# Half-sized weight folds, grouped value products and one row transfer a block in an attention and MLP kernel on eight cores

## The chip, the cores and the metric

One Trainium2 chip, all 8 cores, one launch. Each core takes one of the 8 sequences, and no data passes between cores. The metric is the device time in microseconds of the slowest core.

## The reference

Each sequence has 1024 tokens of 256 features, float32. The layer computes:

```
x   = layernorm(hidden) * g1 + b1
Q, K, V = x . U . V' + bias          16 heads of 16, U is 256x48 and V' 48x16 a head
attn = softmax(causal(Q K^T / 4)) V
h   = hidden + (attn . out_U . out_V + out_b)          rank 192
y   = h + gelu(layernorm(h)*g2+b2 . fc1_U . fc1_V + fc1_b) . fc2_U . fc2_V + fc2_b   rank 128, width 1024
z   = layernorm(hidden + y)
out = layernorm(z + fp8 product(z, kernel) + bias)      both operands rounded to float8_e4m3
```

Scores are made of bfloat16 parts: each of q and k is split in three (high, middle, low) and six of the nine products are stacked along the contraction.

## The kernel before

**Order.** `schedule()` (lines 143 to 382) is a planner that runs on the host. Each step has an engine, a cost in ns, a rank, and the steps that it waits for. Of the first open step of every stage it takes the engine that can start soonest, and on it the step of lowest rank among those that can start within PATIENCE of that. Arrival times of the loads are constants (ARRIVE), and the other transfers share one modelled ring (TRANSFER), free at time 0 (line 294). The result is one static order for each engine (`run`, line 579) and a PSUM bank for each product. Where the planner sees TensorE idle for over 300 ns in the head or tail, it puts filler there: products of zeros (line 857), as many as fit the planned gap.

**Folds.** q_fold, k_fold and v_fold (864 KB each) hold U and a block form of V'. Stage `fold` (line 876) multiplies them out for all 16 heads in 16 products, VectorE copies the result (line 1053), `fold_t` transposes it, ScalarE copies it to wq, wk, wv (line 750). `fold_o` does the same for the output weights (wo).

**Queries and keys.** The sequence has two halves (hf), the heads two halves (f). x is normalised, transposed (`x1_t`), and `qk` (line 906) makes q (w=0) or k (w=1) for one hf and f, 512 columns. ScalarE writes the high part (line 767), VectorE the rest (line 1123) and the middle part (line 1126), GpSimd the low part (line 692). SP writes the three parts to scratch in HBM (`place`, line 622, 384 KB) and, when q and k of a half of heads have landed, reads them back (`fetch`, line 632) for one group of four heads in six transfers of 48, 32 or 16 rows in a row, 768 KB together, to `slots`: 96 rows a head, q against k. `v` (line 915) makes the values, and VectorE adds their bias (line 1131).

**Attention.** Queries are in chunks of 512, 256, 128 and 128; a block is a chunk and a group of four heads, 16 in all. For each block: `max` multiplies queries by keys (line 934) and VectorE reduces the row maxima (lines 1147, 1150); GpSimd splits them into three bfloat16 parts (`max_parts`, lines 723 to 730); `max_rows` transposes them, ScalarE copies them (line 774), and SP writes them as rows 96 to 98 of the queries, one transfer a head (line 642), against rows of ones in the keys. `scores` (line 955) then gives scores less the maximum, with 99 rows, ScalarE takes exp (line 786), and `values` (line 971) multiplies by the values in four column tiles of 17 at a time, one step for each 128 keys: 4, 6, 7 and 8 steps a block. 

**MLP and the rest** of a chunk are stages `ctx_t` to `ln4_apply`, placed between later blocks; `add_biases` (line 694, GpSimd) adds out_b and fc2_b ahead of them, `ffn_w` (line 1055) rounds the last weights. SP's program is, in order: the loads (lines 607 to 615), then place, fetch, max_place and store as planned. ScalarE's queue carries `columns` and `rows` (line 740).

## Time and profile before

| | |
|---|---|
| three runs, median | 266.16 us (264.9 to 291.83) |
| the profiled execution | 265.07 us |
| its span, slowest core (core 0) | 263.0 us |
| spans of the other seven | 257.0 to 261.1 us |
| first half of x landed | 8.3 us |
| first scores on TensorE (line 955) | 63.58 us |
| passes over 512 columns that split q or k (lines 767, 1123, 692) | 0.69, 0.75, 1.2 us |
| fold of the output weights on TensorE | 32.9 to 35.4 us |
| first add_biases on GpSimd | 51.0 us |
| filler on TensorE (line 857), all | 31.9 us |

Times of the trace count from the first instruction of core 0. A product's busy time overlaps the next one's, so the distance between two starts tells more of its cost than its length. "SPq" is SP's queue issuing a transfer; a transfer's time runs from issue to landing. One ring of 16 engines serves all of SP's transfers.

### The profile page before, as it was taken

To read this page: it belongs to the slowest core of one execution; us is meant where nothing else is said; L and a number is where in the kernel's file an instruction comes from. 1 tells how busy PE (TensorE), PEld (TensorE's weight loads), DVE (VectorE), ACT (ScalarE), POOL (GpSimd) and SP (SyncE) were. 2 spreads that over 40 slices of the span, in tenths; PEclk is the share of its full clock that TensorE was granted. 3 is DMA by queue.
4 is the path that set the end of the run, shared out by engine and by line. 5 is a ranking of instruction groups with operands and counts; after the bars stand their busy time and mean duration, and the time that the engine had idled before them with its cause. 6 is when DMAs were issued, how large, how long until landed. Compare 5 with 4: busy or idle time off the path is not lost.

```text
span 263.0 us, 6793 instructions; the slowest of 8 cores (257.0 to 263.0 us)
## 1 busy us (share of the span) xinstructions
PE 245.9 (94%) x2449; PEld 153.2 (58%) x2449; DVE 175.6 (67%) x551; ACT 140.0 (53%) x296; POOL 79.1 (30%) x146
## 2 busy tenths in 40 slices
PE   7899999997999999998999999989899899999981
PEld 7876566454343544574644444457666566778870
DVE  0516686898488888968644339878988763514884
ACT  0132332201547867674877616675897747894511
POOL 1393323288410010015011003286411111151501
PEclk9999999998699999999999999999999999999996
DMA  5996069896833930000000000000001000000011
GB/s 88 261 222 189 29 174 194 188 172 140 151 123 90 217 141 1 3 0 3 1 2 1 0 3 1 3 2 3 3 4 80 4 0 3 3 5 0 2 42 40
DMA packets 8065, 17.03 MB, mean 65 GB/s; under 512 B 1568, under 2 KB 5248, under 8 KB 7616
## 3 DMA queue, kind: packets, MB, share of 16 engines
q1 hardware_dynamic: 7744, 16.19, 26.5%
q10 hardware_dynamic: 288, 0.40, 0.6%
q8 instruction: 20, 0.33, 0.5%
q14 instruction: 13, 0.11, 0.2%
HBM read 12.30 MB, written 4.19 MB: 63 GB/s over the span
## 4 chain that ended last, share of the span: by engine, by line
PE 71%; DVE 9%; DMA 8%; issue 4%; POOL 3%; ACT 2%; SPq 2%; POOLq 0%; DVEq 0%; ACTq 0%
PE bank L955 14%; PE bank L971 13%; PE bank L934 12%; PE bank L1015 6%; PE bank L1021 5%; PE bank L873 5%; PE bank L989 5%; PE bank L857 4%; DMA x<-hidden 3%; PE bank L958 3%; DMA slots<-scratch 3%; PE bank L911 2%; DVE trash L1150 2%; PE bank L1008 1%; DVE st L1092 1%
## 5 line engine op out<-in xcount | busy, mean ns | idle before, releaser
L786 ACT ACTIVATE probs<-bank 128x512 f32<-128x512 f32 (+3 forms) x172 | 84.6, 528 | 34.5 <-PE bank L958 22.9
L1150 DVE CUSTOM_DVE_ANT_0 trash<-bank,mask 128x128 bf16<-128x128 f32 (+3 forms) x128 | 58.9, 485 | 26.5 <-PE bank L934 25.9
L955 PE MATMUL bank<-slots 99*128 99x128 bf16 (+3 forms) x400 | 59.0, 247 | 2.9 <-DMA slots<-m_rows 1.4
L934 PE MATMUL bank<-slots 96*128 96x512 bf16 (+1 forms) x192 | 52.8, 335 | 2.1 <-DVE mx_hi L1150 0.7
L955 PEld LDWEIGHTS bank<-slots 99*128 99x128 bf16 x400 | 30.5, 98 | 34.3 <-ACT probs L786 21.0
L1147 DVE TENSOR_REDUCE mx<-bank 128x1 f32<-128x512 f32 x64 | 44.0, 687 | 6.0 <-PE bank L934 5.4
L971 PE MATMUL bank<-probs,vs 128*17 128x128 f32 (+3 forms) x800 | 45.3, 326 | 0.0
L723 POOL TENSOR_SCALAR m_part<-mx 128x4 bf16<-128x4 f32 (+2 forms) x16 | 4.3, 268 | 101.6 <-DVE mx L1158 86.7
L857 PE MATMUL bank<-warm_zero 128*128 128x128 bf16 x461 | 31.9, 227 | 1.6 <-DVE bank L1048 1.6
L857 PEld LDWEIGHTS bank<-warm_zero 128*128 128x128 bf16 x461 | 29.4, 103 | 2.6 <-DVE bank L1048 1.6
L934 PEld LDWEIGHTS bank<-slots 96*128 96x128 bf16 x192 | 17.7, 99 | 18.3 <-DVE mx L1150 4.7
L971 PEld LDWEIGHTS bank<-probs,vs 128*17 128x17 f32 x800 | 16.2, 96 | 13.7 <-issue 7.3
L958 PE MATMUL bank<-mask_t,ident_b 128*128 128x128 bf16 x128 | 23.9, 224 | 0.0
L683 POOL TENSOR_TENSOR rstd<-var_eps,half_neg 128x1 f32<-128x1 f32 (+2 forms) x14 | 11.0, 783 | 33.4 <-DVE var_eps L1104 32.8
L1015 PE MATMUL bank<-early_p,fc_w 128*128 128x128 f32 (+2 forms) x64 | 16.5, 388 | 0.6 <-ACT early_u L821 0.5
L1021 PE MATMUL bank<-early_u,fc_w 128*128 128x128 f32 (+2 forms) x64 | 16.8, 390 | 0.0
L821 ACT ACTIVATE early_u<-bank,cols 128x128 f32<-128x128 f32 (+2 forms) x32 | 13.6, 475 | 4.9 <-PE bank L1015 4.8
L767 ACT ACTIVATE early_p<-bank,cols 128x512 bf16<-128x512 f32 x8 | 5.5, 687 | 19.0 <-PE bank L911 12.7
L692 POOL TENSOR_TENSOR early_p<-qk_rest,early_p 128x512 bf16<-128x512 f32 x8 | 9.6, 1207 | 15.9 <-DVE early_p L1126 15.9
L958 PEld LDWEIGHTS bank<-mask_t,ident_b 128*128 128x128 bf16 x128 | 12.8, 100 | 2.1 <-issue 0.8
L774 ACT ACTIVATE m_rows<-bank 12x128 bf16<-12x128 bf16 (+2 forms) x16 | 5.8, 365 | 14.4 <-PE bank L873 14.4
L1015 PEld LDWEIGHTS bank<-early_p,fc_w 128*128 128x128 f32 x64 | 9.4, 190 | 4.8 <-ACT early_u L821 2.9
(111 smaller groups left out, 306.3 us busy)
## 6 DMA issues: line engine op xcount, KB each, us to landing
scratch<-early_p SPq DMA_DIRECT2D x8, 384.0 KB, 3.4
slots<-scratch SPq DMA_DIRECT2D x16, 192.0 KB, 5.1
slots<-scratch SPq DMA_DIRECT2D x16, 128.0 KB, 5.6
fc_w<-fc SPq DMA_DIRECT2D x1, 1280.0 KB, 8.0
x<-hidden SPq DMA_DIRECT2D x2, 512.0 KB, 13.2
slots<-scratch SPq DMA_DIRECT2D x16, 64.0 KB, 5.9
early_u<-q_fold SPq DMA_DIRECT2D x1, 864.0 KB, 12.1
early_u<-k_fold SPq DMA_DIRECT2D x1, 864.0 KB, 16.2
```

Source lines behind the costliest of these rows:

```text
L786: act.activation(p[:, u * at_once:(u + 1) * at_once, lo:w], ps[:, :, lo:w], ACT.Exp, scale=SCALE).then_inc(exp_done, 1)
L821: act.activation(hid(c)[:, f, :], psum("fc1_v", c, f)[:, 0:w], ACT.Gelu_apprx_tanh, bias=fc1b[:, f:f + 1]).then_inc(gelu_ok, 1)
L857: pe.matmul(bank[PO][:, 0:P], warm_zero[:, :], warm_zero[:, :], start=True, stop=True)
L873: last = pe.transpose(dst[:, k * P:(k + 1) * P], src, idn[:, :])
L934: pe.matmul(dst[:, 0:k1 - k0], queries(slice(0, KS), g * HG + hh, i * P, P), keys(slice(0, KS), g * HG + hh, k0, k1 - k0), start=True, sto ...
L955: last = pe.matmul(dst[:, k * w + lo:(k + 1) * w], keys(slice(0, KM), h, j * P, P), queries(slice(0, KM), h, q0 + lo, w - lo), start=True, ...
L958: last = pe.matmul(dst[:, k * w + lo:k * w + lo + P], ident_b[:, :], mask_t[:, :], start=False, stop=True)
L971: last = pe.matmul(bank[po][32 * hh:32 * hh + DH + 1, lo:w], vs[:, j, g * HG + hh, :], p[:, hh, lo:w], start=(j == 0), stop=(j == key_step ...
L1015: pe.matmul(dst[:, 0:w], w1v[:, f * P:(f + 1) * P], u_mem[:, place_of(c)], start=True, stop=True).then_inc(hid_pe, 1)
L1021: last = pe.matmul(dst[:, 0:CHUNKS[c][1]], w2u[:, f, :], hid(c)[:, f, :], start=(f == 0), stop=(f == F - 1))
L1147: dve.tensor_reduce(dst, a[:, :], AX.X, ALU.max).then_inc(row_max, 1)
L1150: dve.tensor_tensor_reduce(trash[:, k % TRASH, 0:w], a[:, 0:w], mask[:, HALF - w:HALF], 1.0, 3.0 * NEG, ALU.add, ALU.max, dst).then_inc(ro ...
```

## The change

1. Weight folds of q and k are loaded and folded in halves of heads (f), in the order q0, k0, q1, k1, v, v; each half has its own copy, transpose and copy.
2. `values` takes 1, 2 or 4 key steps at a time for chunks of 512, 256 or 128 queries, all products of the group behind one another.
3. The bias of the values is no longer added to them. It is multiplied by wo (`bias_o`, two products) and added to out_b; the copy of v moves to ScalarE.
4. The middle parts of q and k are cast by ScalarE instead of VectorE.
5. The maxima's rows are 0 to 11 of the queries, all twelve under every head of the group, in one transfer a block; the keys hold, for each head of a group, ones in its three rows and zeros elsewhere. This pattern is made by GpSimd (`head_of`) and copied by two transfers. The parts start at row 16, and the contraction is 112 rows for the maxima and the scores. Rows 0 to 15 of the queries are zero before (filled by VectorE and GpSimd).
6. The fetched rows of the parts go to every second partition.
7. `rows` is stored for every partition and loaded by SP, behind x; the last bias travels with ffn_w.
8. The planner has new ranks, patience and transfer constants.

```diff
-KM = KS + MROWS
-SLOT_RUNS = ((0, 3), (3, 2), (5, 1))
+PAD = 16
+KM = PAD + KS
+SLOT_RUNS = ((0, 3, PAD), (3, 2, PAD + 1), (5, 1, PAD + 1 + 2 * 2 * DH))
+FOLDS = ((0, 0), (1, 0), (0, 1), (1, 1), (2, 0), (2, 1))
...
+VALUES_AT = {512: 1, 256: 2, 128: 4}
+
+
+def value_steps(c):
+
+    n, last = VALUES_AT[CHUNKS[c][1]], key_steps(c)
+    return [range(j, min(j + n, last)) for j in range(0, last, n)]
...
-PATIENCE = {"pe": 25.1, "act": 227.612, "dve": 240.143}
+PATIENCE = {"pe": 15.85, "act": 19.891, "dve": 347.574}
...
-ARRIVE = {"x0": 8000, "q": 14500, "k": 18800, "v": 22500, "x1": 24000, "out": 25500, "ffn": 25000}
-TRANSFER = {"place": (1250, 1900), "fetch": (4500, 2300), "max_place": (2100, 1350)}
-TILING = 75
+ARRIVE = {"x0": 8000, "q0": 10300, "k0": 12300, "q1": 14300, "k1": 16300, "v": 20200, "x1": 22000, "row": 23000, "ffn": 23600, "out": 24600}
+TRANSFER = {"place": (1250, 1900), "fetch": (3900, 2200), "max_place": (100, 1500)}
+TILING = 97
...
-                step("qk.rest", a, "dve", 1230, rank, [("qk.hi", a)] + ([pending["qk.lo"][k - 3]] if k > 2 else []))
-                step("qk.lo", a, "pool", 1200, rank, [("qk.rest", a)])
+                step("qk.rest", a, "dve", 620, rank, [("qk.hi", a)] + ([pending["qk.lo"][k - 3]] if k > 2 else []))
+                step("qk.mid", a, "act", 520, rank, [("qk.rest", a)])
+                step("qk.lo", a, "pool", 1200, rank, [("qk.mid", a)])
...
+            for f in range(2):
+                half = slice(f * FOLD_HALF, (f + 1) * FOLD_HALF)
+                sp.dma_start(fold_half[0, f], q_fold[:, half]).then_inc(loaded[f"q{f}"], 16)
+                sp.dma_start(fold_half[1, f], k_fold[:, half]).then_inc(loaded[f"k{f}"], 16)
             sp.dma_start(folds[2], v_fold).then_inc(loaded["v"], 16)
             sp.dma_start(x[:, TH:T, :], hidden[:, TH:T, :]).then_inc(x_loaded[1], 16)
+            sp.dma_start(row[:, :], rows).then_inc(loaded["row"], 16)
+            sp.dma_start(ffn_in[:, :, :], ffn_w).then_inc(loaded["ffn"], 16)
             sp.dma_start(out_w[0][:, :], out_a).then_inc(loaded["out"], 16)
             sp.dma_start(out_w[1][:, :], out_b).then_inc(loaded["out"], 16)
-            sp.dma_start(fb[:, 0, :], ffn_bias.partition_broadcast(P)).then_inc(loaded["ffn"], 16)
-            sp.dma_start(wf_raw[:, :, :], ffn_w).then_inc(loaded["ffn"], 16)
+
+            sp.wait_ge(head_ok, 3)
+            for hf in range(2):
+                sp.dma_start(slots[0:PAD, 1, hf, :, :].rearrange("p (g h) s -> p g (h s)", g=G),
+                             head_of[:, :, :].rearrange("p h s -> p (h s)").unsqueeze(1).broadcast_to([PAD, G, HG * HALF])).then_inc(heads_placed[hf], 16)
...
-                        sp.dma_start(slots[DH * r0:DH * (r0 + n), w, hf, g * HG:(g + 1) * HG, :].rearrange("p h s -> p (h s)"),
+                        sp.dma_start(slots[p0:p0 + 2 * DH * n:2, w, hf, g * HG:(g + 1) * HG, :].rearrange("p h s -> p (h s)"),
...
-                for hh in range(HG):
-                    sp.dma_start(queries(slice(KS, KM), g * HG + hh, q0, w), m_rows[MROWS * hh:MROWS * (hh + 1), b % 2, 0:w]).then_inc(m_placed[b], 16)
+                dst = slots[0:MROWS * HG, 0, q0 // HALF, g * HG:(g + 1) * HG, q0 % HALF:q0 % HALF + w]
+                sp.dma_start(dst, m_rows[:, b % 2:b % 2 + 1, 0:w].broadcast_to([MROWS * HG, HG, w])).then_inc(m_placed[b], 16)
...
+            pool.memset(head_of[:, :, :].bitcast(F32), ONES).then_inc(head_ok, 1)
+            pool.wait_ge(head_ok, 1)
+            pool.affine_select(out=head_of[:, :, :], in_=head_of[:, :, :], compare_op=ALU.is_ge, fill=0.0,
+                               base=0, pattern=[[-MROWS, HG], [0, HALF]], channel_multiplier=1).then_inc(head_ok, 1)
...
-                pool.memset(slots[KS:KM, 1, :, :, :].bitcast(F32), float(np.uint32(0x3F803F80).view(np.float32))).then_inc(ones_ok, 1)
+                pool.memset(slots[0:PAD, 0, 1, :, :].bitcast(F32), 0.0).then_inc(rows_ok, 1)
...
             def add_biases(t):
 
+                need(pool, bo_sb, 1)
...
-                act.dma_start(row[:, :], rows.partition_broadcast(P)).then_inc(loaded["row"], 16)
...
+            def v(pr):
+                need(act, v_pe, pr + 1)
+                act.activation(vs[:, 2 * pr:2 * pr + 2, :, 0:DH], psum("v", pr)[:, :].rearrange("p (t h e) -> p t h e", t=2, h=H),
+                               ACT.Copy).then_inc(v_sb, 1)
...
+            def qk_middle(hf, f, w):
+                k = th("qk.rest", hf, f, w)
+                need(act, qk_r, k)
+                act.activation(part_of(f, w, 1), qk_rest[:, (k - 1) % 2, :], ACT.Copy).then_inc(qk_mid, 1)
...
+            def fold(n, f):
+
+                dst = free_bank("fold", n, f)
+                pe.wait_ge(loaded[FOLD_LOADED[FOLDS.index((n, f))]], 16)
+                for k in range(PH // 2):
+                    last = pe.matmul(dst[2 * DH * k:2 * DH * (k + 1), 0:D], v_blk[n, f][:, k, :], ut[n, f][:, k, :], start=True, stop=True)
                 last.then_inc(wt_pe, 1)
...
+            def bias_o():
+
+                dst = free_bank("bias_o")
+                need(pe, wo_sb, 1)
+                pe.wait_ge(vb_ok, C)
+                for c in range(C):
+                    last = pe.matmul(dst[:, 0:D], vb_wide[:, c, :], wo[:, c, :], start=(c == 0), stop=(c == C - 1))
+                last.then_inc(bo_pe, 1)
...
                 if u == 0:
+                    pe.wait_ge(zero_rows_ok, 1)
+                    if halves(c) > 1:
+                        pe.wait_ge(rows_ok, 1)
                     for hf in range(halves(c)):
+                        pe.wait_ge(heads_placed[hf], 16)
                         pe.wait_ge(placed[hf][g], 16 * 2 * len(SLOT_RUNS))
...
+                for jj in group:
+                    lo, _ = diagonal(c, jj)
+                    p = prob(b, jj)
+                    for hh in range(HG):
+                        last = pe.matmul(bank[po][32 * hh:32 * hh + DH + 1, lo:w], vs[:, jj, g * HG + hh, :], p[:, hh, lo:w],
+                                         start=(jj == 0), stop=(jj == key_steps(c) - 1))
+                last.then_inc(pv_pe, len(group))
...
+            dve.memset(slots[0:PAD, 0, 0, :, :].bitcast(F32), 0.0).then_inc(zero_rows_ok, 1)
...
-                need(dve, qk_r, k)
-                dve.tensor_copy(part_of(f, w, 1), qk_rest[:, (k - 1) % 2, :]).then_inc(qk_mid, 1)
...
-                dve.tensor_tensor(vs[:, 2 * pr:2 * pr + 2, :, 0:DH], psum("v", pr)[:, :].rearrange("p (t h e) -> p t h e", t=2, h=H),
-                                  vb.to_broadcast([P, 2, H, DH]), ALU.add).then_inc(v_sb, 1)
+                dve.tensor_tensor(ob, psum("bias_o")[:, 0:D], ob, ALU.add).then_inc(bo_sb, 1)
```

## Rows read from the trace of the kernel before

**Rows 1.** The page, part 1: busy us, share of the span, instructions.

```profile
PE 245.9 (94%) x2449; PEld 153.2 (58%) x2449; DVE 175.6 (67%) x551; ACT 140.0 (53%) x296; POOL 79.1 (30%) x146
```

**Rows 2.** Windows: length; PE, PEld, DVE, ACT, POOL busy us; granted clock, DMA share, GB/s.

```profile
63.60:122.00 58.40, 57.28 (x475) 28.54 (x476) 44.72 (x160) 37.67 (x90) 11.70 (x34) 0.94 0.38 90
160.00:232.50 72.50, 69.77 (x917) 44.97 (x916) 53.45 (x155) 53.39 (x111) 24.09 (x47) 1.00 0.03 9
```

**Rows 3.** Windows, line 857 alone: PE and PEld busy us, then as in rows 2.

```profile
15.60:31.70 16.10, 5.31 (x83) 4.81 (x83) 1.00 0.55 139
44.30:63.60 19.30, 5.84 (x72) 4.76 (x72) 1.00 0.83 164
```

**Rows 4.** The chain of waits, in order of time: start, us, what.

```profile
26.41 1.97 PE bank L911 x4
...
31.75 3.17 DMA scratch<-early_p
...
37.16 7.08 DMA slots<-scratch
...
44.70 1.76 PE bank L922 x8
...
58.46 0.80 SPq L642
...
60.71 2.73 DMA slots<-m_rows
```

**Rows 5.** Windows, columns as in rows 2.

```profile
8.30:13.30 5.00, 3.98 (x72) 3.80 (x69) 3.80 (x13) 1.28 (x1) 2.65 (x7) 1.00 1.05 264
24.60:31.70 7.10, 7.08 (x39) 4.01 (x40) 5.04 (x18) 2.48 (x3) 2.28 (x2) 1.00 0.17 55
34.90:44.20 9.30, 9.30 (x34) 6.11 (x34) 6.37 (x11) 1.97 (x3) 1.37 (x2) 1.00 0.83 169
44.20:49.40 5.20, 5.05 (x22) 3.20 (x22) 3.98 (x16) 0.00 (x0) 1.16 (x1) 1.00 1.07 248
...
63.50:70.00 6.50, 6.27 (x29) 2.76 (x33) 3.17 (x13) 3.96 (x8) 4.66 (x9) 0.53 1.04 190
```

**Rows 6.** DMA issues at 1.64, 7.39 and 40.60 us: KB each, us to landing.

```profile
early_u<-k_fold SPq DMA_DIRECT2D x1, 864.0 KB, 16.2
...
wf_raw<-ffn_w SPq DMA_DIRECT2D x1, 128.0 KB, 17.2
...
scratch<-early_p SPq DMA_DIRECT2D x1, 384.0 KB, 8.8
```

**Rows 7.** Groups by line and shape: count, busy us, mean ns, idle before.

```profile
L786 ACT ACTIVATE probs<-bank 128x512 f32<-128x512 f32 x116 | 65.1, 597 | 21.1 <-PE bank L958 10.0 <-PE bank L955 5.7 <-PE bank L971 3.1
...
L1126 DVE CAST early_p<-qk_rest 128x512 bf16<-128x512 f32 x8 | 3.9, 483 | 0.3
...
L1131 DVE TENSOR_TENSOR vs<-bank,row 128x512 f32<-128x512 f32 x4 | 2.7, 687 | 0.5 <-PE bank L922 0.5
```

**Rows 8.** The timeline of GpSimd: start, us, what.

```profile
1.47 0.29 POOL L662 TENSOR_SCALAR_AFFINE_SELECT ident<-ident 128x128 f32<-128x128 f32 x1 [0.24 <-POOL ident_b L659]
...
13.29 6.95 POOL L676 MEMSET slots<- 3x8192 f32 x1
```

**Rows 9.** The timeline of TensorE around values steps (line 971): start, us, what.

```profile
172.48 0.63 PE L971 MATMUL bank<-probs,vs 128*17 128x128 f32 x16
173.04 0.45 PE L955 MATMUL bank<-slots 99*128 99x128 bf16 x5
...
176.30 0.39 PE L955 MATMUL bank<-slots 99*128 99x128 bf16 x4
176.62 0.41 PE L971 MATMUL bank<-probs,vs 128*17 128x128 f32 x8
176.97 0.40 PE L955 MATMUL bank<-slots 99*128 99x128 bf16 x4
177.20 0.33 PE L934 MATMUL bank<-slots 96*128 96x384 bf16 x1
```

More of the change, by code:

```diff
@@ L44 @@
 NEG = -1.0e30
+ONES = float(np.uint32(0x3F803F80).view(np.float32))
 SCALE = DH ** -0.5
@@ L249, in schedule @@
             step("add_biases", (t,), "pool", 1520, 10 * c * G + 20,
-                 [("v", (T // 2 - 1,)), ("qk", (1, 1, 1)), ("ln1_apply", (T - 1,)), ("x1_t", (1, C - 1))])
+                 [("bias_o.out", ()), ("v", (T // 2 - 1,)), ("qk", (1, 1, 1)), ("ln1_apply", (T - 1,)), ("x1_t", (1, C - 1))])
         for ch in range(C):
@@ L382, in schedule, with build @@
     return order, bank_of
-def build(nc, hidden, q_fold, k_fold, v_fold, out_a, out_b, fc, ffn_w, columns, rows, ffn_bias, scratch, out):
+def build(nc, hidden, q_fold, k_fold, v_fold, out_a, out_b, fc, ffn_w, columns, rows, scratch, out):
     ORDER, BANKS = schedule()
@@ L564, in build @@
         stored = [sem(f"stored{c}") for c in range(NC)]
-        read_by = {"fold.out": wt_sb, "fold_t.out": fold_sb, "fold_o.out": wo_sb, "x1_t.out": x1t_sb, "qk.rest": qk_r, "v.out": v_sb,
+        read_by = {"fold.out": wt_sb, "fold_t.out": fold_sb, "fold_o.out": wo_sb, "bias_o.out": bo_sb, "x1_t.out": x1t_sb, "qk.rest": qk_r, "v.out": v_sb,
                    "max.out": row_max, "max_rows.out": mt_sb, "exp": exp_done, "out_norm.out": ctx_ok, "ctx_t.out": ct_sb,
@@ L963, in values @@
                 w = CHUNKS[c][1]
-                lo, _ = diagonal(c, j)
-                p = prob(b, j)
-                if j == 0:
+                group = next(js for js in value_steps(c) if j in js)
+                if group[0] == 0:
                     need(pe, o_copied, b)
@@ L1229, in _ @@
                 "ln4_apply": apply(4, "h", "h"),
[L1230 removed]
+                "qk.rest": qk, "bias_o.out": bias_o, "max.out": row_maxima, "max_join": max_join,
                 "out_norm.out": out_norm, "out_proj.out": out_proj, "fc2_v.out": fc2_v, "quant": quant, "quant_p": quant_p(dve), "ffn_sum": ffn})
```

199 lines of the change are left out of this document (105 added, 94 removed).

## The prediction, made before the result was known

> **What bounds the kernel now.** I read the page's busy times first: TensorE is busy for 94% of the span [rows 1]. That is no proof, since matmuls overlap, so I asked for the stages. From 63.6 us, where the first scores run, TensorE is busy for 57.3 of 58.4 us and for 69.8 of 72.5 us, while VectorE has 44.7 and 53.5 [rows 2]. There TensorE sets the pace. Before 63.6 it doesn't: it runs filler (line 857) for 5.3 us in 15.6 to 31.7 and for 5.8 us in 44.3 to 63.6 [rows 3]. The chain of waits tells what the head waits for: the product of k starts at 26.41 only, since k's weights came late and were folded behind the product of q; the write of its parts to scratch is issued at 31.75 and lands at 34.92, the last fetch of the first head group at 44.24, the rows of maxima of block 0 are issued from 58.46 and land at 63.44 [rows 4]. The rate of the transfers says that from 34.9 on the ring of SP is as good as full (DMA share 0.83 to 1.07), while it is nearly idle in 24.6 to 31.7 (55 GB/s, share 0.17) [rows 5]. So there are two places to win: the head (folds, ring, maxima), and TensorE's own time from 63.6 us on.
>
> **Folds by halves.** k_fold is issued at 1.64 and lands 16.2 us later, at 17.84 [rows 6]. The first half of x lands at 8.3 (table), and 8.3 to 13.3 moves 264 GB/s [rows 5], so a half of 432 KB takes about 1.7 us: q0 at 10.1, k0 at 12, k1 at about 16. (row, 385 KB, no longer runs beside them.) The fold, its copy and its transpose are half as long; both first halves are ready when x1_t is, at about 15.6 to 16.2. The products of q and k (1.95 us each, [rows 4]) then run back to back, 15.8 to 19.5. Behind the second: ScalarE 0.69, VectorE 0.75, ScalarE's cast, about 0.6 (a ScalarE pass over 512 columns, [rows 7]; VectorE took 0.44), GpSimd 1.2, hops 0.3: the write can be issued at about 23.1, against 31.75 now. That is 8.6 us, but it isn't all paid out. The loads sit in the same ring in front: the last, issued at 7.39, lands 17.2 us later, at 24.6 [rows 6]. That a transfer waits for what is ahead in the ring is seen in the write issued at 40.6, which took 8.8 us [rows 6] instead of 3.2 [rows 4]. The change issues 137 KB less in loads, and 512 KB more for the indicator rows (two copies into 16 partitions). At 162 to 264 GB/s these 512 KB are 2.0 to 3.2 us: the ring is free at about 26.5. The two writes of 384 KB at some 220 GB/s and the landing take 4.5 us more: written at 31.0, against 34.92. From there the first group took 9.3 us, with one more write ahead of it; the second write of the other half may now be ahead too, but both are then early. I take 8.8: placed at 39.8, which is 4.4 us earlier. Bounds: 0 (the ring takes all of it back) and 8.6.
>
> The Trainium skill, "SBUF — State Buffer", section on door 1 (the DMA port swizzle), says that a transfer to partitions 0 to 15 reaches only four of sixteen ports, 104 GB/s at 1 MiB. By it, as an estimate, the indicator rows would hold the ring for 5 us, and the sum below would be 2.5 us higher. No row of this trace shows such a copy alone.
>
> **Preparing the indicator rows.** GpSimd makes head_of before the first rstd at 10.30. Its affine_select of 128 columns takes 0.29 us, and its fill of 8192 columns 6.95 us [rows 8]. Two selects of 2048 columns are between 1.7 us each (0.85 ns a column) and 4.6 us each (16 times 0.29); with the fill of 1024 columns GpSimd is free at 6.5 to 12.2. At the upper end rstd is 1.9 us late, and the ring, due at 26.5, still hides it. I take 0. VectorE's fill of 4096 columns, some 3.5 us at the same rate, ends before x lands. GpSimd's later fill is half as wide as before, 3.5 us for 6.95, and was hidden. SP waits for head_of behind its loads, the last issued at 7.39, and nothing but these copies and the writes (due at 21) is queued behind that wait.
>
> **From placed to first scores.** This took 63.58 - 44.24 = 19.3 us. The four row copies of block 0 are issued over 2.25 us (58.46 to 60.71) before the last can start, and that one lands 2.73 us later [rows 4]; one transfer leaves the 2.73, and takes 2.2 off. VectorE loses v's additions (0.69, two) and a cast (mean 0.48) from the stretch of the maxima [rows 7], 1.9 us; since TensorE's products of v stand in that chain too [rows 4], I count 1.2 (bounds 0 and 1.9). So 15.9 us, and the first scores at 55.7. The maxima also wait for the indicator rows (27 us) and for GpSimd's fill (18): neither is last. add_biases now waits for bias_o on GpSimd, where max_parts is queued behind it; out's fold ran at 32.9 to 35.4 and add_biases at 51 (table), which leaves 13 us of cover. The row transfer is issued at about 53, when the remaining fetches may still be in the ring: 4.7 MB from 31 us on at 220 GB/s ends at 52.4; at 169 GB/s it would end at 59. I add 0.6: first scores at 56.3, 7.3 us earlier. Work that ran before the first scores now partly runs behind them, but 5.8 us of filler stood in that stretch, so I charge 1.0. Net 6.3.
>
> **Values grouped.** A values step after other work pays for the change of tiling. A visit of 8 instructions of 128 columns lasts 0.35 us from its start to the next line's start, one of 16 lasts 0.56 [rows 9]; 8 instructions are worth 0.21, so leaving costs 0.13. Entering: after four score products the next line starts 0.23 us later (176.97 to 177.20), but a values step 0.32 later (176.30 to 176.62), so 0.09. A visit costs 0.22 us. Going through the timeline of TensorE I count 69 visits for the 100 steps (53 of them of a single step; some steps already fall together). The change gives at most 16 + 12 + 8 + 8 = 44. So 25 to 29 fewer, since steps will still fall together by chance: 27 times 0.22 = 5.9 us. The bounds are 0, if ScalarE's exps (0.60 us for a step of four heads, [rows 7], against 0.23 + 0.21 + 0.06 us of TensorE) set the pace in the chunks of 128, and 6.4. I take all of 5.9, as TensorE is 96% busy there and has maxima and MLP to fill gaps with.
>
> **The rest.** bias_o adds two float32 products with 256 columns, four instructions, on TensorE; eight such ones of v take 1.76 us [rows 4], so 0.9, and about 0.4 on VectorE. That is work, whether or not a wait is filled with it; I charge it in full. ScalarE gets eight casts and four copies, 7.2 us at 0.6, nearly all in the head, where it idles most of the time; should they meet the exps of block 0, they cost up to 1 us each for three of them. The row copies of the other 15 blocks free SP for 2 us each; their waits cost nothing now beyond block 0. The contraction of 112 rows instead of 96 or 99 streams the same columns; the 0.21 us that eight passes of 128 rows cost [rows 9] leave no room for a price by rows. The planner's other constants move the order: 0, bounds -4 and +4 (an order that meets the waits better or worse).
>
> **Sum.** The profiled execution took 265.07 us with a span of 263.0. 265.07 - 6.3 - 5.9 + 0.9 = 253.8; the median of the runs shown is 266.16, 0.4% above it. Forecast 253.8 us.
>
> **Rivals.**
> A, the ring is faster than I think. The fetches now write every second partition, and the ring moved 169 GB/s at first and 248 GB/s just after [rows 5], so the slower figure need not be a limit. If all goes at 248, four groups and the writes take 19 us instead of 21 to 28, the first group is placed at 36.5 and the first scores come 10.5 us earlier: so 265.07 - 9.5 - 5.9 + 0.9 = 250.6, and with 3.6 of the planner's 4 us it is 247. Chance 0.25. (The same section of the Trainium skill says that 64 contiguous partitions reach no more ports than 32, by which 48 rows spread over 95 partitions reach more than 48 in a row; it speaks for this rival, and no row here shows it.)
> B, TensorE is not the bound in attention: in the narrow chunks a step's exps last longer (0.60 us) than its products. Against it stands that ScalarE is busy for 53.4 of 72.5 us only [rows 2]. If it holds, the grouped values give nothing: 265.07 - 6.3 + 0.9 = 259.7. Chance 0.12.
> C, the head gives nothing, since the ring is full from 0 to 60 us and only its idle 7 us are exchanged for the indicator rows and a queue in front of the first row transfer: 265.07 - 5.9 + 0.9 = 260.1. Chance 0.08.
> D, slower: the filler is sized for the planned start. The planner's ring doesn't know the loads; if it plans the first scores at 50 and they come at 66 (every second partition slower, 6 us a group), TensorE stands idle for the difference, and the granted clock falls to its lower level, 1.2 instead of 2.4 GHz, as it did here in 63.5 to 70.0 (mean 0.53, [rows 5]), after a stretch with the wait for the rows in it. Two or three such stretches cost 3.3 us each: 265.07 + 2.4 + 8 - 5.9 + 0.9 = 270.5. It decides once the first scores are later than 66. Chance 0.05.
> The change doing nothing at all of what it says is excluded for the transfers; for the visits it is in B.
>
> **How the numbers follow.** Forecast 0.50, A 0.25, B 0.12, C 0.08, D 0.05. The limit of 2%, about what a measurement of this kernel tells from no change, is 260.8. Nearly all of the forecast's and A's cases, two thirds of B's and half of C's lie below it: faster 0.85, within 2% 0.10, slower 0.05. Range 245 to 261: it leaves out D, the top of C and the bottom of A.
>
> **What would show it.** First scores at 56.3 (54 to 58.5); write of the first half landed at 31 with its issue near 23; first group placed near 40; one row transfer of block 0 landing within 3 us; about 42 values visits, most of them double or fourfold in the narrow chunks; TensorE's stage behind the first scores 5 us shorter in sum; no new wait of TensorE above 2 us. The forecast is wrong if the head moves by under 3 or over 10 us, or if the span behind the first scores shrinks by less than 2 or more than 8 us.

## The result, and the profile after

The changed kernel takes 266.75 us (median of 15 runs), the kernel before 264.18 in the same session (15 runs). The ratio is 1.011, with a 95% interval of 1.008 to 1.015: some 3 us slower, within the 2% that count as no change here. Forecast were 253.8 us and a range of 245 to 261. Now and then an execution of either kernel is in a slower state, up to 292 us long, with the cores of one die at a lower granted clock; the ratios leave these out. The profiled execution has a span of 265.0 us. First its page, busy us and share of the span, against [rows 1]:

```profile
PE 237.5 (90%) x2329; PEld 151.7 (57%) x2329; DVE 174.5 (66%) x544; ACT 145.2 (55%) x311; POOL 81.4 (31%) x151
```

TensorE has 8.4 us less to do than before, and still the span is 2 us longer: the work went, and waits came. From the chain of waits of the same core, the head (start, us, what), against [rows 4]:

```profile
23.75 9.16 DMA scratch<-early_p
...
36.05 5.48 DMA slots<-scratch
...
57.74 3.34 DMA slots<-m_rows
61.08 0.14 issue
61.22 0.38 PE bank L1023
```

The write is issued 8.0 us earlier than before, but takes 9.2 us in place of 3.2. The first group is placed at 41.5 (44.2 before) and the first scores come at 61.2 (63.6). Then TensorE's waits (us in total, times, longest), and the issues in SyncE's queue around 70 to 80 us (start, us, instruction, count), of after and then of before:

```profile
PE bank L1023 <- DMA slots<-m_rows: 7.5, 4, 4.3
...
PE bank L953 <- DMA out_wb<-out_b: 2.4, 1, 2.4
```

```profile
69.21 0.88 SPq L683 DMA_DIRECT2D slots<-m_rows  x1
70.14 7.83 SPq L673 DMA_DIRECT2D slots<-scratch  x12
78.01 1.28 SPq L676 DMA_DIRECT2D fc_w<-fc  x1
79.34 0.87 SPq L683 DMA_DIRECT2D slots<-m_rows  x1
```

```profile
78.27 2.75 SPq L642 DMA_DIRECT2D slots<-m_rows  x4
81.06 6.24 SPq L632 DMA_DIRECT2D slots<-scratch  x12
87.34 0.42 SPq L635 DMA_DIRECT2D fc_w<-fc  x1
```

The new plan has the maxima's rows of block 2 (issued at 79.34) behind the twelve fetches of the last two head groups and the 1280 KB load of the MLP's weights; before, they went first. They land 6.9 us after their issue, where those of block 0 took 3.3; the chain of after has it:

```profile
79.34 6.86 DMA slots<-m_rows
```

The windows of after (length; PE, PEld, DVE, ACT, POOL busy; granted clock, DMA share, GB/s) show what TensorE does meanwhile:

```profile
29.00:37.00 8.00, 8.00 (x20) 5.38 (x20) 4.11 (x12) 1.19 (x2) 2.34 (x2) 0.57 0.43 129
43.00:47.00 4.00, 4.00 (x19) 2.73 (x19) 2.31 (x12) 1.19 (x2) 0.00 (x0) 0.57 0.91 174
79.30:86.30 7.00, 2.71 (x31) 1.11 (x23) 2.38 (x12) 1.44 (x6) 0.00 (x0) 0.86 0.60 210
86.30:100.00 13.70, 13.66 (x104) 6.42 (x105) 9.16 (x31) 8.46 (x20) 1.13 (x5) 0.82 0.03 5
```

From 79.3 us on it works for 2.7 of 7.0 us, and behind the gap the granted clock is at its lower level (1.2 in place of 2.4 GHz) for about a third of the next stretch: mean 0.82 over 13.7 us. On all cores it fell there, for 3.4 to 6.8 us.

To compare kernels over the eight cores I took five marks from the timelines of each profiled run. Medians over the cores, in us; the tail is the time from the last values product to the end of the span, and the ratio is that of the timed runs to the kernel before in the same session, with its 95% interval. a1 to a4 and c4 are edits of the kernel after, b1 to b4 and c1 to c3 of a2, d1 to d4 of c1:

```
kernel                 1st max  1st scores  block 2  last values  tail  ratio
before                   44.3      62.9       84.8      231.1     28.7
after                    39.9      59.5       83.9      231.4     31.2  1.011 (1.008-1.015)
a1_rows_first            38.9      57.3       78.2      229.7     31.2  1.009 (1.005-1.013)
a2_fc_late               39.2      58.4       80.1      225.1     31.2  0.987 (0.983-0.992)
a3_heads_late            37.9      58.2       84.4      230.9     31.2  1.009 (1.006-1.013)
a4_rows_in_a_row         40.7      60.1       86.9      234.3     31.2  1.015 (1.011-1.018)
b1_heads_pool            36.1      58.1       81.3      226.8     31.2  0.984 (0.981-0.987)
b2_values_apart          39.5      59.2       80.4      250.2     36.8  1.105 (1.101-1.109)
b3_x1_early              39.7      59.7       81.6      225.9     31.3  0.996 (0.992-1.000)
b4_late_zero             39.9      60.8       82.8      236.2     32.6  1.027 (1.024-1.031)
c1_heads_act             35.4      53.3       74.6      219.9     31.3  0.971 (0.965-0.977)
c2_small_product         40.2      60.1       81.9      237.6     30.9  1.032 (1.028-1.037)
c3_rows_by_four          39.8      60.5       87.3      243.4     31.2  1.061 (1.055-1.067)
c4_rows_first_fc_last    40.1      59.1       80.0      225.3     31.2  0.983 (0.975-0.991)
d1_heads_only            35.5      53.7       79.8      226.6     31.2  0.997 (0.994-1.000)
d2_x1_first              36.0      55.5       76.5      221.6     31.2  0.977 (0.971-0.984)
d3_rows_first            35.4      54.7       76.0      220.4     31.2  0.972 (0.967-0.977)
d4_late_less             35.6      55.3       77.0      222.0     32.9  0.979 (0.974-0.984)
```

The marks come from one execution each, and its cores differ (first scores of after: 52.8 to 61.7 us). Seven of these kernels have the same order up to the first scores (after, a1, a2, b2, b4, c2, c4); their medians lie at 38.9 to 40.2 us for the first maxima and at 57.3 to 60.8 for the first scores. A difference in the head that is smaller than this says nothing.

### The profile page after: what moved, and what is told of

The parts are those of the page before. It is cut to its first block, busy times and chain, and to the rows that moved or that the text cites. A ratio compares the mean times of both kernels' runs of the same rounds, so it can differ in the third digit from the quotient of the medians.

```text
span 265.0 us, 6553 instructions; the slowest of 8 cores (256.8 to 265.0 us)
## 1 busy us (share of the span) xinstructions
PE 237.5 (90%) x2329; PEld 151.7 (57%) x2329; DVE 174.5 (66%) x544; ACT 145.2 (55%) x311; POOL 81.4 (31%) x151
## 4 chain that ended last, share of the span: by engine, by line
PE 58%; DVE 11%; DMA 10%; issue 7%; POOL 5%; SPq 5%; ACT 2%; POOLq 0%; DVEq 0%; ACTq 0%
PE bank L1023 11%; PE bank L1041 10%; PE bank L1002 9%; DMA slots<-m_rows 5%; PE bank L930 5%; PE bank L975 4%; PE bank L914 4%; PE bank L1091 4%; SPq L673 4%; DMA scratch<-early_p 3%; PE bank L1085 3%; PE bank L1059 3%; DMA slots<-scratch 2%; PE bank L1026 2%; DVE trash L1219 2%
## 5 line engine op out<-in xcount | busy, mean ns | idle before, releaser
L843 ACT ACTIVATE probs<-bank 128x512 f32<-128x512 f32 (+3 forms) x172 | 83.4, 526 | 37.1 <-PE bank L1026 26.8
L1023 PE MATMUL bank<-slots 112*128 112x128 bf16 (+3 forms) x400 | 57.6, 246 | 7.9 <-DMA slots<-m_rows 7.5
L1216 DVE TENSOR_REDUCE mx<-bank 128x1 f32<-128x512 f32 x64 | 44.0, 687 | 17.9 <-PE bank L1002 16.7
L1002 PE MATMUL bank<-slots 112*128 112x512 bf16 (+1 forms) x192 | 50.6, 334 | 3.5 <-DMA slots<-scratch 1.8
L1023 PEld LDWEIGHTS bank<-slots 112*128 112x128 bf16 x400 | 31.1, 98 | 35.7 <-ACT probs L843 18.4
L1041 PE MATMUL bank<-probs,vs 128*17 128x128 f32 (+3 forms) x800 | 40.0, 323 | 0.0
L1002 PEld LDWEIGHTS bank<-slots 112*128 112x128 bf16 x192 | 17.4, 99 | 16.5 <-issue 4.0
L914 PE MATMUL bank<-warm_zero 128*128 128x128 bf16 x337 | 23.9, 232 | 1.6 <-DVE bank L1118 1.6
L914 PEld LDWEIGHTS bank<-warm_zero 128*128 128x128 bf16 x337 | 22.1, 105 | 3.6 <-DVE bank L1118 1.6
L1041 PEld LDWEIGHTS bank<-probs,vs 128*17 128x17 f32 x800 | 18.4, 97 | 10.0 <-issue 4.2
L733 POOL TENSOR_TENSOR rstd<-var_eps,half_neg 128x1 f32<-128x1 f32 (+2 forms) x14 | 11.1, 795 | 22.0 <-DVE var_eps L1176 21.6
L1091 PE MATMUL bank<-early_u,fc_w 128*128 128x128 f32 (+2 forms) x64 | 15.9, 386 | 0.0
L1091 PEld LDWEIGHTS bank<-early_u,fc_w 128*128 128x128 f32 x64 | 9.5, 191 | 3.6 <-issue 3.3
L1235 DVE RECIPROCAL rden<-bank 128x4 f32<-128x4 f32 (+2 forms) x16 | 3.3, 206 | 11.9 <-PE bank L930 11.6
```

The lines of the kernel that those rows point to most:

```text
L843: act.activation(p[:, u * at_once:(u + 1) * at_once, lo:w], ps[:, :, lo:w], ACT.Exp, scale=SCALE).then_inc(exp_done, 1)
L914: pe.matmul(bank[PO][:, 0:P], warm_zero[:, :], warm_zero[:, :], start=True, stop=True)
L1002: pe.matmul(dst[:, 0:k1 - k0], queries(slice(0, KM), g * HG + hh, i * P, P), keys(slice(0, KM), g * HG + hh, k0, k1 - k0), start=True, sto ...
L1023: last = pe.matmul(dst[:, k * w + lo:(k + 1) * w], keys(slice(0, KM), h, j * P, P), queries(slice(0, KM), h, q0 + lo, w - lo), start=True, ...
L1041: last = pe.matmul(bank[po][32 * hh:32 * hh + DH + 1, lo:w], vs[:, jj, g * HG + hh, :], p[:, hh, lo:w], start=(jj == 0), stop=(jj == key_s ...
L1091: last = pe.matmul(dst[:, 0:CHUNKS[c][1]], w2u[:, f, :], hid(c)[:, f, :], start=(f == 0), stop=(f == F - 1))
```

## The experiments

**Whose turn it is in SyncE's queue.** Two edits of the kernel after; the plan of all engines else is kept.

```
a1, a2: in fetch()      -  if (hf, g) == (1, G - 1): sp.dma_start(fc_w, fc)
        in max_place()  +  if b == 2: sp.dma_start(fc_w, fc)
a1 also, in ORDER       +  move(("max_place", (2,)), ahead_of=("fetch", (1, 2)))
```

> SyncE's list alone is changed: the row transfer of block 2 goes ahead of the twelve fetches of group (1, 2), and the load of the fc weights goes behind that row transfer instead of behind the fetches of (1, 3). Theory T1 (the row transfer of block 2 stands behind 24 fetches and a 1280 KB load, and the scores of blocks 2 to 3 wait for it): TensorE's idle stretch at 79.3 to 86.3 us (2.7 of 7.0 us busy) and most of its wait for m_rows (7.5 us) go, the half-clock stretch behind it goes or shrinks, and since TensorE is over 90% busy from there to the end, the whole gains 3 to 7 us: 0.975 to 0.99 of the kernel after, that is 0.985 to 1.0 of the kernel before. Rival R1 (later stages take the time back, as VectorE, ScalarE or the order of the plan are as late there): the gap at 79 to 86 goes but the last values end within 1.5 us of where they did, ratio to before 1.005 to 1.015. Rival R2: the fetches of group (1, 2), now late, hold block 4's scores instead.

> Only the load of the fc weights (1280 KB, 7.8 us from issue to landing) moves: from behind the fetches of group (1, 3) to behind the row transfer of block 2, so that the row transfer no longer shares the ring with it, though it still stands behind the 24 fetches. If the ring's load makes the row transfer land 6.9 us after its issue (3.3 us when nothing else moves), it lands about 3 us earlier here and the whole gains 1.5 to 3 us (ratio to before about 1.00 to 1.005). If it is the place behind the fetches' issue alone (24 x 0.6 us on SyncE) that costs, next to nothing is gained here (1.008 to 1.014), and the gain is all in the kernel with the row transfer first.

Moving the load alone gives 2.4 points (1.011 to 0.987, 6.4 us): twice the upper end of what I expected, and T1's whole price. Moving the rows first as well gave nothing, and its trace says why: with the load now ahead of the fetches, TensorE waited for those, and for the rows behind them. TensorE's waits in a1, and its SyncE queue:

```profile
PE bank L1029 <- DMA slots<-m_rows: 6.1, 4, 4.1
PE bank L1008 <- DMA slots<-scratch: 5.4, 1, 5.4
```

```profile
78.71 0.51 SPq L689 DMA_DIRECT2D fc_w<-fc  x1
79.28 9.88 SPq L679 DMA_DIRECT2D slots<-scratch  x12
89.21 1.20 SPq L687 DMA_DIRECT2D slots<-m_rows  x1
```

My edit had two effects of opposite sign, so a third kernel parts them: rows first as in a1, the load behind the rows of block 3 (`b == 3`).

> SyncE's list again with the row transfer of block 2 ahead of the fetches of group (1, 2), as in the first kernel tried, where however the fc load stood between that transfer and these fetches and nothing was gained; here the fc load goes behind the row transfer of block 3. If what costs is the fc load ahead of something that TensorE waits for (the row transfer of block 2 in the kernel after, the fetches of group (1, 2) there), this one is as fast as the kernel with the fc load behind block 2's rows: ratio 0.980 to 0.990. If the place of the row transfer behind twelve fetches costs by itself, it is 1 to 3 us faster than that: 0.975 to 0.983. If moving the fetches of (1, 2) back costs by itself (blocks 3 and 4 need them), 0.99 to 1.01.

As fast as a2 (0.983 and 0.987, intervals that overlap). The cost is the 1280 KB ahead of anything that TensorE needs next; a price of the place behind twelve fetches does not show, and d3 below finds none either. The windows of a2 confirm the gap's end, 6.4 of 7 us busy at full clock:

```profile
79.00:86.00 7.00, 6.43 (x62) 3.21 (x61) 4.96 (x23) 4.61 (x12) 0.00 (x0) 1.00 0.62 222
86.00:93.00 7.00, 7.00 (x64) 3.10 (x63) 5.76 (x20) 4.62 (x13) 1.13 (x5) 1.00 0.06 11
```

**The indicator rows on the ring.** In a3 the two copies are issued behind the fetches of group (0, 0).

```
-  for hf in range(2): sp.dma_start(slots[0:PAD, 1, hf], head_of ...)      # behind the loads
+  in fetch():  if (hf, g) == (0, 0): the same two copies
```

> The two copies of the indicator rows (512 KB on 16 partitions) are issued behind the fetches of group (0, 0) instead of at 8.6 and 9.4 us, where they took 21.6 us to land. Theory T2 (they hold part of the DMA engines while the folds, x and the ffn weights load): the loads land earlier, the write of (0, 0) lands about 2 to 3 us after its issue less than the 9.2 us of the kernel after, and first scores come 1 to 3 us earlier unless the copies land late behind the fetches, in which case the first scores wait for them (a DMA wait on heads_placed in the trace). Rival: the copies fill ring time that nobody needs (they are slow because 16 partitions are few, not because they take much of the engines), and first scores come within 0.7 us of 61.2 us on core 0 and 55.9 us on core 4; the ratio to before stays 1.008 to 1.014.

The first write is issued at 24.48 on core 0 and its fetch starts at 27.35, 2.9 us later in place of 9.2. So the copies did hold it. But now the second write and its fetches stand behind them, the first scores gain no more than the scatter of the marks (58.2 against 59.5), and the whole nothing. The copies have to leave the ring.

The copies also slowed the loads issued ahead of them. The second part of the output weights (`out_b`) landed 17.4 to 21.4 us after its issue in after, and 14.4 to 15.0 in c1, below, where the copies are off the ring. For it TensorE waits on six of the eight cores of after, up to 2.4 us, and on none of a3, b1, c1 and d1. On core 2 this wait, and the products of v that run behind it at the lower clock (16 in 6.3 us, 3.7 on core 5), set the first maxima, at 43.2 us: for the group's fetches TensorE does not wait there.

In b1 GpSimd writes the rows (two copies of 16 partitions by 4096 words), on top of a2:

```
+  def heads(hf): pool.tensor_copy(slots[0:PAD, 1, hf] as F32, head_of broadcast to G groups)
+  heads(0) ahead of the memset in constants(); heads(1) behind the rstd of x1's norm
```

> On top of the kernel with the fc load late: the indicator rows are written by two GpSimd copies (16 partitions, 4096 fp32 words each) in place of the two transfers, the first ahead of its zero memset at 12.5 us, the second behind the rstd of x1's norm at about 34 us, where the trace shows GpSimd without work until 47.5. With the copies off the ring ahead of it, the write of (0, 0) should land 2.9 us after its issue, as it did when the copies came behind the fetch, against 9.2 us: the first group is placed 4 to 6 us earlier, and unlike there nothing delays the next write and fetches. Theory T2: first scores 2 to 5 us earlier and the ratio to before 0.968 to 0.98. Rival T3: the products for the second half (x1 ranked last) and VectorE set the first scores, and no more than 1 us is gained: 0.984 to 0.988. GpSimd's zero memset then ends at about 19.6 instead of 16 us, against its first subtraction at 20.2; if that slips, the first write is late by as much.

The first maxima come 3.1 us earlier (39.2 to 36.1), the first scores 0.3, which is nothing, and the whole stays at 0.984. Core 4's timelines have the reason, VectorE's first, then GpSimd's, and last what VectorE took in a2:

```profile
33.78 3.98 DVE L1193 TENSOR_SCALAR early_x<-x,mv,rstd 128x256 f32<-128x256 f32 x2 [1.14 <-POOL rstd L738]
```

```profile
33.71 3.59 POOL L715 COPY slots<-head_of 16x4096 f32<-16x4096 f32 x1
```

```profile
33.99 0.73 DVE L1186 TENSOR_SCALAR early_x<-x,mv,rstd 128x256 f32<-128x256 f32 x2 [1.14 <-POOL rstd L733]
```

In a2 the same two norm applies took 0.73 us. Here they end only behind GpSimd's copy, which started 0.07 us ahead of them, and TensorE waits 3.3 us for x1. The Trainium skill, "SBUF — State Buffer", section "SBUF: two separate sides", says that GpSimd and VectorE, the latter in some of its instructions, take a shared pair of ports exclusively, for the whole instruction; this trace agrees, with 3.98 against 0.73 us. c1 gives the second copy to ScalarE:

```
-  heads(1) on GpSimd
+  act.activation(slots[0:PAD, 1, 1] as F32, head_of broadcast, ACT.Copy)  # behind v(1)
```

> The kernel with the fc load late; the indicator rows of the first half are written by a GpSimd copy at 12 us, those of the second half by a ScalarE copy behind the evacuation of the second v product (about 33 us), where ScalarE's trace shows 6.8 us without work. With both on GpSimd, VectorE's last norm apply of x1 took 3.98 us in place of 0.73, beside the GpSimd copy of 3.59 us, and TensorE waited 3.3 us for it at 35.6 us. Theory T2 with that side effect as the reason that nothing was gained: the apply is back at 0.7 us, the maxima start at about 35.5 us as a median over the cores, the first scores come 19 us behind them at 54 to 55.5 (58.4 with the fc load late alone), and the ratio to before is 0.970 to 0.979. Rival: what sets the first scores is not the first group's landing but the work planned among the maxima, and the ratio is 0.983 to 0.989.

All as T2 said, and a little better: first scores 5.1 us ahead of a2's, the whole 0.971, 255.2 us against 262.9 in that session. On core 4 ScalarE's copy takes 3.60 us from 32.62 on, and the two norm applies beside it, from 33.28 on, take 0.73 again. The chain of waits of c1 in the head:

```profile
25.56 3.38 DMA scratch<-early_p
...
32.06 4.99 DMA slots<-scratch
...
52.02 2.72 DMA slots<-m_rows
54.74 0.14 issue
54.88 0.38 PE bank L1032
```

d1 is c1 with the fc load back in the change's place:

> The kernel after with the indicator rows written by GpSimd (first half) and ScalarE (second half) alone; the fc load stays where the change put it, ahead of the row transfer of block 2. If the two causes are separate and add up (the fc load cost 2.4%, the indicator rows' transfers 1.6%), the ratio to before is 1.0114 less 0.016: 0.992 to 0.999. Rival: with the first scores 4 us earlier, the row transfer of block 2 is needed earlier too and stands longer behind the fetches and the load, so that the gain of the head is lost there: 1.005 to 1.013.

0.997: both causes add up. From 0.997 to c1's 0.971 is the load again, 2.6 points (2.4 above), and from 1.011 to 0.997 the copies, 1.4 points (1.6 from a2 to c1).

**What the grouping is worth.** b2 has `VALUES_AT` at 1 for all widths and a new plan; c2 keeps a2's plan and adds, between the steps of a group,

```
+  if jj > group[0]: pe.matmul(bank[po][:, 384:392], ident_b, mask_t[:, 0:8], start=False, stop=False)
```

> On top of the kernel with the fc load late: the values of one step each again (the plan has 79 visits to the values in place of 44; until the first scores it is the same plan). Theory T5 (a visit costs TensorE about 0.22 us where it is the bound, which is from 100 to 230 us): 35 visits cost 7.7 us where all count and about 5 where the plan takes some back, so the ratio to before is 1.004 to 1.018 against 0.987. Rival: TensorE does not bound these stages (exp, casts and the maxima do), and the ratio stays within 0.983 to 0.992.

> The kernel with the fc load late, the same plan, and a small product of the full array (128 rows, 8 columns, into columns of the values' bank that these chunks don't use) between the steps of a values group in chunks 1 to 3: 56 of them, so that TensorE changes the shape of its products as often as it would with the steps one by one. The output is not changed by it. Theory T5 (a change of shape to the values and back costs about 0.22 us, and TensorE bounds the stretch from 100 us on): 56 times 0.22 to 0.28 us is 12 to 16 us, ratio 1.03 to 1.05 to before against 0.987. Rival: TensorE has slack there, or the change of shape costs nothing when the weights are loaded meanwhile: under 5 us, ratio below 1.006.

c2 costs 0.0453 of 263 us, 11.9 us for 56 products: 0.21 us each, and TensorE pays all of it. The traces agree: on core 4 a group of four steps of 128 queries takes 1.12 us to the next product's start in a2, and 1.71 us in c2 with three small products in it, 0.20 each. This holds the small product's own time, which no run parts from the change of shape; products of 128 columns on the full array follow one another at 0.06 us in these traces, so a visit is worth 0.15 us or more, and 0.21 at most. b2 is 31 us slower, four times what 35 visits cost, and most of it falls behind block 11 (on core 4 the scores of block 12 end at 200.3, those of block 13 start at 216.8). The planner's constants came with grouped values, and the new plan breaks down elsewhere; why, no run shows. That run says nothing on the visit.

**The single row transfer.** On top of a2, four transfers of twelve rows, one for each head:

```
-  sp.dma_start(slots[0:12, 0, .., 4 heads, ..], m_rows broadcast to 4 heads)
+  for hh in range(HG): sp.dma_start(slots[0:12, 0, .., g * HG + hh, ..], m_rows[:, b % 2, 0:w])
```

> The kernel with the fc load late, and the twelve rows of maxima of a block go in four transfers (one for each head of the group, twelve rows each) in place of one. The kernel before issued four as well, of three rows. The prediction gave the single transfer 2.2 us of the way to the first scores. If that holds, the stretch from the transfer's issue to the first scores is 1.5 to 2.5 us longer (3.3 us for one transfer, 4.98 in the kernel before), and beyond the first block it costs nothing where the rows are ahead of need: ratio to before 0.993 to 0.997 against 0.987. If each block's rows are late, up to 5 us: 1.005. If the issue of the four is hidden: 0.984 to 0.990.

Far outside all three: 19 us slower than a2. First the SyncE queue, then TensorE's waits, of c3, on core 1, in a profile of its longest execution (282.0 us, the median is 279.8):

```profile
84.14 3.08 SPq L682 DMA_DIRECT2D slots<-m_rows  x4
```

```profile
PE bank L1024 <- DMA slots<-m_rows: 17.6, 9, 3.4
```

Four issues take 3.1 us where one takes 0.9, and TensorE waits for rows nine times, 17.6 us in all (5.1 on core 1 of a2). In the kernel before four transfers, of three rows each and not twelve, cost TensorE one wait a core, at block 0, of 0.4 to 1.4 us. My reading is that its plan had the maxima run further ahead and that the new plan spends that lead: the single transfer is then a condition of the plan, not a saving of 2 us in one place. What the twelve rows add to three was not tried.

**Contiguous rows.** a4 writes partitions 16 to 63, 64 to 95, 96 to 111 instead of every second one.

> The slot rows that the fetches write lie in a row again (partitions 16 to 63, 64 to 95, 96 to 111) instead of every second partition. The products are the same sums. In the kernel after, SyncE takes 0.59 us to issue a fetch against 0.42 before, and a fetch lands in a median of 4.0 to 4.3 us against 5.1 to 5.9 before. If the spread is the cause of both, the twelve fetches of two groups cost SyncE 5.0 instead of 7.7 us here and each transfer takes about 1 us longer. T1's mechanism then loses some 4 us ahead of block 2's row transfer, which would give 1 to 3 us of the whole; the first fetch, on the path to the first scores, would land about 1 us later. Net expected between -2.5 and +1 us: ratio to before 1.002 to 1.015.

A fetch is issued in 0.42 us again in place of 0.59, and lands in 5.3, 6.1 and 6.7 us in place of 4.0, 4.3 and 4.3 (medians by size). In sum no difference shows: 1.015 against 1.011, intervals that overlap.

**The rest of the plan.** Each of these changes ranks and plans anew, but for d2 and d3, which move entries of the finished plan.

```
b3 (on a2)  RANK_X1 4301 -> -1391            b4 (on a2)  MLP_LATE all 0
d4 (on c1)  MLP_LATE of chunk 1 2308 -> 600  d3 (on c1)  c4's order in SyncE's queue
d2 (on c1)  ffn_w behind x1's statistics, x1's transposes ahead of the first maxima;
            ScalarE's copy of the indicator rows moves behind x1's transposes too
```

> On top of the kernel with the fc load late: the rank of x1's norm as in the kernel before (-1391 for 4301), so VectorE does x1's statistics ahead of the ffn weights, and x1's transposes stand ahead of the first maxima on TensorE instead of among them. The rest is planned anew: the products for (1, 0) and (1, 1) still stand among the maxima of block 0. Theory T3 (x1 ranked last makes VectorE and TensorE late in the head): first scores 0.5 to 2 us earlier, fewer half-clock stretches in 29 to 47 us, ratio to before 0.978 to 0.986. Rival: the maxima of block 0 take as long whatever the order, since the four products stand there as before: 0.984 to 0.991; and the filler (24 products now ahead of the first maxima, where x1 was) may hold them back by up to 1 us.

> On top of the kernel with the fc load late: the four offsets that postpone the end of each chunk's MLP (ln3, quantisation, the last product, ln4) are zero, the plan is made anew; until the first scores it is the same. Theory T4 (the kernel after leaves the end of chunks 1 and 2 to the tail, which takes 31.1 us behind the last values against 28.8 before): the tail shortens by 1.5 to 3 us, the stage ahead of it grows by 0 to 2, ratio to before 0.978 to 0.990. Rival: what leaves the tail comes into a stage where TensorE or VectorE is the bound and costs as much there or more: 0.987 to 0.998.

> The best kernel so far (fc load late, indicator rows by GpSimd and ScalarE), with the order of VectorE and TensorE changed by hand in the head and nothing planned anew: VectorE does x1's last statistics ahead of the ffn weights (three of their eight steps behind the statistics, five behind the last norm apply), TensorE does x1's two transposes ahead of the first maxima. Theory T3 (x1 ranked last costs time in the head): TensorE's idle time at 33 to 36 us is used by the transposes, the first product of the second half comes 1 to 2 us earlier and the first scores 0.5 to 2 us earlier: ratio 0.963 to 0.970. Rival: VectorE's queue ahead of the first maxima is as long as before (it is the same work), and the first scores don't move: 0.969 to 0.975; if the ffn weights now push the maxima back, up to 0.98.

> The best kernel so far (indicator rows by GpSimd and ScalarE) with the row transfer of block 2 ahead of the fetches of group (1, 2) and the fc load behind block 3's rows. With the fc load late alone the two orders did not differ (0.983 against 0.987, intervals that overlap). If the place behind twelve fetches costs up to 1 us (TensorE's waits for rows there are 1.2 us in all), 0.967 to 0.972; if it costs nothing, 0.969 to 0.975.

> The best kernel so far with the offset that postpones the end of chunk 1's MLP at 600 in place of 2308, the plan made anew; it first differs at the norm ahead of the ffn product of the third chunk (tile 6), so that only the tail changes its order. Theory T4 (the tail of 31.2 us against 28.8 before comes of this order): 1 to 2.5 us shorter, ratio 0.963 to 0.968. Rival T4b: the tail is longer because VectorE has 21.7 us of work in it against 17.2 (63 instructions against 53), which this order does not change: 0.969 to 0.975.

None is faster than its base. T3 falls: x1 ahead of the ffn weights brings nothing in either form (d2's interval overlaps c1's; it moved ScalarE's copy as well, so it is no clean test of the order alone). d3 is like c1. T4 falls too: the tail grows from 31.2 and 31.3 us to 32.6 (b4) and 32.9 (d4).

## Why the prediction was wrong, step by step

**Folds by halves.** Right in its first part: write issued at 23.75 (forecast 23.1). That the first maxima came at 39.9 as a median (forecast 39.8) is partly luck. On core 0 the write landed at 32.9 and not at 31.0, and the group was placed at 41.5. I had priced the indicator rows by their bytes, 2.0 to 3.2 us of the ring. (By the sizes in both traces the change loads some 127 KB less and not 137, which moves nothing.) The run without them (c1) has the first maxima at 35.4 against 39.2, so they cost 3.8 us, and the write itself lands in 3.4 in place of 9.2 us. They also held back the output weights and with them TensorE, which I had not in the sum at all. From the Trainium skill, "SBUF — State Buffer", section on door 1, I had an estimate of 5 us beside them: the measured 3.8 us lie between the two. The runs show the time, not the ports.

**From placed to first scores.** This step failed: 15.9 us forecast, 19.6 measured (59.5 less 39.9; before 18.6 by the same marks). The row transfer gave 1.6 us (3.34 against 4.98 from first issue to landing), not 2.2. But when the first group comes earlier, work that was done ahead of it stands among its maxima: all four products of x1's half, two of v and x1's transposes, where before two and one were left (core 0). I had charged 1.0 for that. The first scores moved by 3.4 us, not 7.3. The lower clock has a small part in it on core 0: in 43 to 47 us (mean 0.57) the first of the four products takes 2.75 us where the next takes 1.88. The stretch at 29 to 37 us, behind the wait for the output weights, cost nothing there, as TensorE then waited 1.8 us for the first group. With the ring free the stretch from the first maxima to the first scores is 17.9 us (c1).

**No new wait.** The step that decided: "the planner's other constants: 0, bounds -4 and +4". SyncE's list came out with the load and twelve fetches ahead of a row transfer. I had checked the queue that is moved for block 0 only. The term stood at nothing with no row behind it. It cost 6.4 to 6.8 us by the ratios (after against a2, d1 against c1). By the marks 2.7 and 4.8 us of it lie between the first scores and block 2, 2.5 and 1.5 behind block 2; that this second part is the lower clock behind the gap is read from its place, no run has the one without the other. Rival D had the mechanism (TensorE idle, then a slow clock) but at the first scores and by another cause.

**Values grouped.** 44 visits as counted, 0.15 to 0.21 us each, and c2 has TensorE as the bound; rival B falls. But the term of 5.9 us was not paid out. It shows as less busy time at the values' line. Narrow and half-wide values products from block 2 on, of before (core 4) and of a2 (core 1), at a mean clock of 0.98 or more:

```profile
L971 PE MATMUL bank<-probs,vs 128*17 128x128 f32 x536 | 23.2, 280 | 0.0
...
L971 PE MATMUL bank<-probs,vs 128*17 128x256 f32 x176 | 12.9, 383 | 0.0
```

```profile
L1041 PE MATMUL bank<-probs,vs 128*17 128x128 f32 x536 | 19.1, 274 | 0.0
...
L1041 PE MATMUL bank<-probs,vs 128*17 128x256 f32 x176 | 12.2, 383 | 0.0
```

That is 4.8 us for the same 712 instructions. From block 2 to the last values, however, a2 needs 145.0 us and before 146.3: of the gain 1.3 us are left, though the load is out of the way. The maxima have part of the rest: 43.2 against 39.9 us of them fall in this stretch, as the plan's lead is shorter. And in the whole run TensorE waits 3.0 us for the maxima's parts from GpSimd (1.8 before) and 2.3 to 5.1 us for rows (cores 4 and 1 of a2; 0.4 to 1.4 before). How these add up to the missing 4 to 5 us is argued, not shown by a run.

**The tail.** 31.2 us against 28.7, a further 2.5 that no step had. VectorE has 21.7 us of work in it against 17.2 on core 4 (63 instructions against 53), as the plan leaves more of the MLP to the end. That this is the cause is argued from the counts only; the two kernels that tried the offsets did not shorten it, and it stays open.

**Sum.** By the medians: first scores -3.4, from there to block 2 +2.5, to the last values +1.2, the tail +2.5. The forecast's gain in the head was half lost before the first scores, and the wait behind the one load in SyncE's queue took most of the rest. The gain in attention was small even without that load: from the first scores to the last values before needs 168.2 us, after 171.9, a2 166.7 and c1 166.6. So c1, without the two causes, is no proof of the forecast. Its 255.2 us look near the 253.8, but against the kernel before in its session it gains 7.7 us where 11.3 were forecast, and that by errors of opposite sign, which is luck: the head gains 9.6 us and not 7.3, attention 1.6 and not some 5, and the tail loses 2.6.

## What to carry to other kernels

After a change of plan, read each in-order queue to its end, and hold every large load against the small transfers behind it: one 1280 KB load ahead of a 48 KB transfer cost 6.4 us of 266, and the cure was to issue it one row transfer later. Copies into few partitions are priced by a measured copy, not by bytes. When a constant of a planner is tested, keep the finished plan and change one entry of it; the new plan for single value steps moved the time by 31 us and told nothing of the visit. Marks of one execution scatter by some us from core to core: compare them with kernels that share the order up to there.

## What the runs showed of the hardware

A fetch that writes every second partition costs SyncE 0.59 us for each issue against 0.42, and lands 1.3 to 2.4 us sooner (medians by size, after against a4). Two copies of 256 KB into 16 partitions, issued behind the loads, took 21.6 us to land, held a 384 KB write for 9.2 us that took 3.4 without them, and made a load issued just ahead of them land up to 21.4 us after its issue (15.0 at most in c1). Two VectorE passes over 256 columns were held for 3.3 us by a GpSimd copy of 16 partitions; a ScalarE copy of the same size beside them did not hold them (0.73 us).
